# Zero products behind two projections and between the transposes ahead of the output projection, with the table load, the middle row and the flag moved

## The diff under test

Two pairs of zero products are put behind the first and the second projection (into bank 1), and three pairs around the steps `B 1` and `AX` (into bank 4). ScalarE's load of the SiLU table moves from ahead of the copy of the turned attention output to behind it. The middle row, the projected output less its mean, is made on ScalarE (input plus a negated mean) and not on VectorE; VectorE computes the negated mean for it. The reduction of the turned maximum and the flag move ahead of `Y1` on VectorE.

```diff
--- before.py
+++ after.py
@@ -69,6 +69,7 @@
 SCORE = [(0, 1), (2, 3)]
 TURNED = [4, 5]
 OUT_BANK, MISC = 6, 7
+SPARE_BANK = 1
 SCORE_PARTS = {3: [(3, 0)], 2: [(2, 0)], 1: [(1, 0), (0, BANK)]}
 SHIFTED = [4, 5, 7]
 
@@ -104,7 +105,7 @@
     def root(*rows):
         pool.extend(("LN", SLOT[t]) for t in rows)
 
-    pe += [("WARM", 10, TURNED[1]), ("WMEAN",), ("PJ", 0), ("PJ", 1), ("PJ", 2), ("XT",), ("PJ", 3), ("KT", 0), ("PJ", OWN), ("KT", 1), ("PJ", 4),
+    pe += [("WARM", 10, TURNED[1]), ("WMEAN",), ("PJ", 0), ("WARM", 2, SPARE_BANK), ("PJ", 1), ("WARM", 2, SPARE_BANK), ("PJ", 2), ("XT",), ("PJ", 3), ("KT", 0), ("PJ", OWN), ("KT", 1), ("PJ", 4),
            ("KT", 2), ("PJ", 5), ("QT", 0), ("KT", 3), ("QT", 1), ("PJ", 6), ("KT", 4), ("PJ", 7)]
     act += [("TABLE",), ("V", 0), ("KH", 0), ("XC",), ("KH", 1), ("KE", 0), ("V", 1), ("V", 2), ("KH", 2), ("V", 3), ("KE", 1), ("KH", 3), ("QH", 0), ("QH", 1),
             ("KE", 2), ("V", 4), ("QE", 0, 1), ("KE", 3), ("QE", 1, 1), ("KH", 4), ("V", 5), ("QE", 0, 0), ("QE", 3, 1), ("KH", 5), ("KH", 6),
@@ -223,10 +224,10 @@
         shifted(g, 4)
     for b in range(1, SB):
         values(1, b)
-    pe += [("B", 1), ("AX",), ("WO",)]
-    act += looks[5:7] + [("OC", 1), ("SILU",), ("AX",)] + looks[7:] + [("XU",)]
+    pe += [("WARM", 2, TURNED[0]), ("B", 1), ("WARM", 2, TURNED[0]), ("AX",), ("WARM", 2, TURNED[0]), ("WO",)]
+    act += looks[5:7] + [("OC", 1), ("AX",), ("SILU",)] + looks[7:] + [("Y_MID",), ("XU",)]
     dve += dve_looks[4:10] + [("B", 0)] + dve_looks[10:11] + [("B", 1), ("AX",)] + dve_looks[11:]
-    dve += [("MOST",), ("Y1_STATS",), ("Y_MID",), ("Y1",), ("TURNED",), ("FLAG",), ("XU",), ("X2_STATS",), ("X2",)]
+    dve += [("MOST",), ("Y1_STATS",), ("TURNED",), ("FLAG",), ("Y1",), ("XU",), ("X2_STATS",), ("X2",)]
     pe += [("WARM", 5, TURNED[0]), ("MOST",), ("WARM", 5, TURNED[0]), ("XU",), ("LARGE",)]
     pool += [("Y1",), ("X2",), ("XU",)]
     return pe, act, dve, pool
@@ -274,7 +275,7 @@
         mv = sb("mv", [P, NORMS, 2])
         rstd = sb("rstd", [P, NORMS])
         expo = sb("expo", [P, 1])
-        neg_mean = sb("neg_mean", [P, 1])
+        neg_mean = sb("neg_mean", [P, 3])
         rowmax = sb("rowmax", [P, NKV, QB])
         m_hl = sb("m_hl", [P, NKV, QB, 2], F32R)
         inv_sum = sb("inv_sum", [P, NU, QB, CG])
@@ -704,6 +705,9 @@
                 elif kind == "AX":
                     act.wait_ge(ax_done, 1)
                     nc.scalar.copy(turned_heads(at_hi, 0), attended_heads(0)).then_inc(ahi_ready, 1)
+                elif kind == "Y_MID":
+                    act.wait_ge(neg_ready, 1)
+                    nc.scalar.activation(y_mid[:], bank[3][:], ACT.Identity, bias=neg_mean[:, 0:1]).then_inc(y_mid_ready, 1)
                 elif kind == "XU":
                     act.wait_ge(x2t_done, 1)
                     nc.scalar.copy(x2T_half(x2T_hi, 0), turned_half(0)).then_inc(x2hi_ready, 1)
@@ -730,8 +734,8 @@
             hidden_high(2)
             hidden_high(3)
 
-            act.wait_ge(neg_ready, 1)
-            nc.scalar.activation(y_sb[:], y_sb[:], ACT.Identity, bias=neg_mean[:, 0:1]).then_inc(centred_ready, 1)
+            act.wait_ge(neg_ready, 2)
+            nc.scalar.activation(y_sb[:], y_sb[:], ACT.Identity, bias=neg_mean[:, FIN - ATT:FIN - ATT + 1]).then_inc(centred_ready, 1)
 
         @block.vector
         def _(dve):
@@ -744,6 +748,10 @@
                     dve.wait_ge(eps_ready, 2)
                 dve.wait_ge(stats_ready, slot + 1)
                 nc.vector.bn_aggr(mv[:, slot], stats[:, slot]).then_inc(mean_ready, 1)
+
+            def negated_mean(slot):
+                dve.wait_ge(mean_ready, slot + 1)
+                nc.vector.tensor_scalar(neg_mean[:, slot - ATT:slot - ATT + 1], mv[:, slot, 0:1], -1.0, None, ALU.mult).then_inc(neg_ready, 1)
 
             def mean_var(src, slot):
                 statistics(src, slot)
@@ -844,10 +852,7 @@
                 elif kind == "Y1_STATS":
                     dve.wait_ge(wo_done, 1)
                     mean_var(bank[3], ATT)
-                elif kind == "Y_MID":
-
-                    dve.wait_ge(mean_ready, ATT + 1)
-                    nc.vector.tensor_scalar(y_mid[:], bank[3], mv[:, ATT, 0:1], None, ALU.subtract).then_inc(y_mid_ready, 1)
+                    negated_mean(ATT)
                 elif kind == "Y1":
 
                     dve.wait_ge(rstd_ready, ATT + 1)
@@ -969,7 +974,7 @@
             mean_var(y_sb[:], FIN)
 
             dve.wait_ge(mean_ready, FIN + 1)
-            nc.vector.tensor_scalar(neg_mean[:], mv[:, FIN, 0:1], -1.0, None, ALU.mult).then_inc(neg_ready, 1)
+            negated_mean(FIN)
             dve.wait_ge(centred_ready, 1)
             dve.wait_ge(rstd_ready, FIN + 1)
             dve.wait_ge(x2s_ready, 1)
```

## The program it belongs to

```python
x = L0_attn_hidden_states                      # (1, 1024, 512)
x = x + _layernorm(_L0_attn_ref(_layernorm(x), Wq, Wk, Wv, Wo))
x = x + _layernorm(_L0_ffn_ref(_layernorm(x), gate_wq, gate_scale, up_wq, up_scale, down_wq, down_scale))

# attention
logits = jnp.einsum('bhqd,bhkd->bhqk', q, k) * scale        # causal mask, softmax
out = jnp.einsum('bhqk,bhkd->bhqd', attn, v)
return out.transpose(0, 2, 1, 3).reshape(bsz, q_len, NH * HD) @ Wo.T

# feed-forward, 512 -> 1792 -> 512
h = jax.nn.silu(gate) * up
return _dequant_linear(h, down_wq, down_scale)
```

## The kernel as it stood

| what | value |
| --- | --- |
| time, median of 3 runs | 116.21 us (115.94 to 116.46) |
| profiled execution: its time, and the span of its slowest core (7) | 115.84 us, 114.0 us |
| spans of cores 0 to 7 | 113.7, 112.8, 113.2, 112.6, 112.9, 113.5, 112.9, 114.0 us |
| mean granted TensorE clock of cores 0 to 7 | 0.98, 0.991, 0.991, 0.996, 0.989, 0.977, 0.99, 0.979 |
| core 7: busy share of PE, DVE, ACT, POOL | 88%, 71%, 53%, 29% |
| core 7: the first three projections of `PJ` (24 products) | begin at 8.60 us, 5.42 us in all |
| core 7: transfer of x transposed that the chain waits for | 11.62 to 23.23 us |
| core 7: transposes of `B 1`, then of `AX` | 75.79 to 76.42 us, 76.83 to 77.71 us |
| core 7: five zero products of 512 columns, full clock | 1.25 us |
| core 7, end of the kernel: the negated mean (L972), the centring on ScalarE (L734) | 0.17 us, 0.73 us |

### Profiler output for the unedited kernel

The page is one execution under the profiler, slowest core; times in us unless marked ns, Lnnn a source line. Parts: engine busy times, 40 slices in busy tenths (PEclk is TensorE's granted clock), DMA queues, the critical chain, the costliest instruction groups (busy, mean ns, idle before and its releaser), DMA issues.

```text
span 114.0 us, 1860 instructions; the slowest of 8 cores (112.6 to 114.0 us)
## 1 busy us (share of the span) xinstructions
PE 100.6 (88%) x604; PEld 71.4 (63%) x604; DVE 80.9 (71%) x191; ACT 60.4 (53%) x116; POOL 33.0 (29%) x68
## 2 busy tenths in 40 slices
PE   6989999999987799999999989968996999999900
PEld 2458883879853388776556765535744888898600
DVE  5017738987899889999988969988187245647362
ACT  5000224678978488898688997889001213223120
POOL 7900605885570266555404000000010300000010
PEclk9999999999999999999999999997699999999997
DMA  3699999999999999999999600000000000000002
GB/s 110 163 283 316 300 290 313 324 374 352 313 326 329 296 332 335 310 277 287 352 342 362 227 30 0 6 0 0 0 0 3 0 0 6 0 0 0 6 0 92
DMA packets 5194, 20.11 MB, mean 176 GB/s; under 512 B 832, under 2 KB 1600, under 8 KB 4288
## 3 DMA queue, kind: packets, MB, share of 16 engines
q0 software_dynamic: 720, 11.01, 29.8%
q1 hardware_dynamic: 4464, 8.97, 25.4%
HBM read 19.72 MB, written 0.26 MB: 175 GB/s over the span
## 4 chain that ended last, share of the span: by engine, by line
PE 56%; ACT 10%; DMA 10%; SPq 9%; issue 6%; DVE 4%; POOL 1%; DVEq 0%; ACTq 0%
PE bank L984 35%; PE score L984 18%; DMA xT<-x_t 10%; SPq L493 9%; PE score L1000 2%; ACT prob L687 2%; ACT kT L656 1%; DVE stats L739 1%; ACT L695 1%; PE bank L1000 1%; ACT qT L674 1%; ACT qT L679 1%; ACT v_sb L650 1%; ACT k_st L663 1%; DVE y_mid L850 1%
## 5 line engine op out<-in xcount | busy, mean ns | idle before, releaser
L807 DVE CUSTOM_DVE_ANT_0 score<-score,mask_sb 128x512 f32<-128x512 f32 (+3 forms) x32 | 25.6, 854 | 2.6 <-PE score L984 2.6
L687 ACT ACTIVATE prob<-bank 128x512 f32<-128x512 f32 (+2 forms) x40 | 20.4, 560 | 5.1 <-PE bank L984 3.9
L555 POOL TENSOR_TENSOR rstd<-mv,expo 128x1 f32<-128x1 f32 x12 | 6.9, 572 | 52.5 <-DVE mv L746 52.5
L984 PE MATMUL bank<-qT,kT 128*128 128x512 f32 (+3 forms) x64 | 16.9, 332 | 1.2 <-ACT prob L687 0.3
L984 PE MATMUL score<-kT,qT 128*128 128x512 f32 (+1 forms) x48 | 15.2, 400 | 1.0 <-ACT kT L656 0.7
L984 PE MATMUL bank<-wkv,xT 128*128 128x256 f32 x64 | 15.1, 383 | 0.8 <-DVE wkv L768 0.6
L984 PEld LDWEIGHTS bank<-qT,kT 128*128 128x128 f32 x64 | 10.6, 188 | 6.3 <-ACT prob L687 2.9
L984 PEld LDWEIGHTS bank<-wkv,xT 128*128 128x128 f32 x64 | 11.7, 190 | 2.8 <-issue 1.0
L701 ACT ACTIVATE looked<-w_gu_first 128x1024 bf16<-128x1024 f32 x9 | 9.5, 1055 | 0.4 <-DMA w_gu_first<-ffn_gu 0.3
L984 PE MATMUL bank<-no_data 128*128 128x512 bf16 x25 | 8.5, 482 | 1.1 <-POOL no_data L566 1.1
L984 PE MATMUL bank<-prob,v_sb 128*32 128x448 f32 (+7 forms) x128 | 9.2, 411 | 0.0
(11 more groups left out here) (128 smaller groups left out, 181.0 us busy)
## 6 DMA issues: line engine op xcount, KB each, us to landing
w_gu_first<-ffn_gu POOLq DMA_DIRECT2D x3, 2048.0 KB, 19.3
w_down<-ffn_down POOLq DMA_DIRECT2D x1, 3584.0 KB, 34.7
xT<-x_t SPq DMA_DIRECT2D x8, 256.0 KB, 9.3
x_sb<-x SPq DMA_DIRECT2D x8, 256.0 KB, 11.5
wq_raw<-w_q SPq DMA_DIRECT2D x1, 1024.0 KB, 9.8
wo_raw<-wo SPq DMA_DIRECT2D x1, 1024.0 KB, 10.3
w_gu_last<-ffn_gu POOLq DMA_DIRECT2D x1, 1024.0 KB, 23.7
gate_sc<-gate_scale SPq DMA_DIRECT2D x1, 896.0 KB, 21.3
```

The source lines that it names most:

```text
L555: nc.gpsimd.tensor_tensor(rstd[:, slot:slot + 1], mv[:, slot, 1:2], expo[:], ALU.pow).then_inc(rstd_ready, 1)
L687: nc.scalar.activation(prob[:, g % CG, PROB_AT[b]:PROB_AT[b + 1]], bank[SHIFTED[turn % 3]][:, ST_FIRST[b]:ST_FIRST[b] + ST_WIDTH[b]], ACT. ...
L807: op = nc.vector.tensor_tensor_reduce(sc, sc, mask_sb[:, S - width:S], 1.0, -3 * BIG, ALU.add, ALU.max, rowmax[:, g, qb:qb + 1])
L984: return nc.tensor.matmul(o, l, r, start=start, stop=stop)
```

## A guess before measuring

The bound was taken as one serial chain, attention output to feed-forward. Core 7 gains about 1.1 us, undropped cores lose about 0.65, so the slowest core falls 0.2, to 116.0 us, range 115.1 to 117.2.

## Measured

Faster: a run takes 0.73% less time than it did.

The changed kernel takes 115.33 us (median of 15 runs) against 116.21 us for the kernel before (15 runs). The ratio is 0.9927, with a 95% interval of 0.9897 to 0.9956: faster by 0.73%, about 0.85 us. Two of the 15 runs of the kernel before took 124.56 and 125.45 us, in a slower state of the chip; the ratio is formed without such runs.

What follows compares the result with a forecast made beforehand.

Steps and rivals of the forecast that it cites:

- The middle row: Making it on ScalarE with VectorE's negated mean, in place of 0.75 us on VectorE, costs 0 to 0.15 us more.
- the fall of the clock and its cure: TensorE's clock falls around 78 to 82 us on cores 0, 5, 7; three filler pairs prevent it, saving up to 2 us.
- the sum: Core 7 goes from 114.0 to about 112.9 us; cores at 112.8 to 113.2 rise about 0.65; slowest falls 0.2.
- the wait for the maximum: Before the statistics, VectorE's maximum waits for ScalarE's last two looks, delayed by the table load: 0.8 us lost on undropped cores.
- the gain at the flag: Before the first gate product, the flag made ahead of the rows shrinks TensorE's 1.10 us pause by 0.1 to 0.25.
- The early pairs: At the projections they add 0.86 us to TensorE, hidden by the wait for transposed x until 23.2 us; 0 to 0.3 leaks.
- The other side: TensorE's pause before the middle rows' transposes grows 0.8 us, its clock falls in the first gate product: about 117.4; slower 0.24.

## Afterwards

### Why the prediction was right, and which of its terms were off

The prediction was 116.0 us in a range of 115.1 to 117.2, with no change over 0.5% as the likeliest case (0.44) and faster at 0.32. The time is 115.33 us, faster by 0.73%. The direction, the fall of the clock and its cure held. Two terms of the sum were mis-sized: the wait for the maximum was put too high and the gain at the flag too low, so the forecast gain of 0.2 us came out as 0.85. The time lies 0.2 us above the lower end of a range of 2.1 us, and the case called likeliest did not come.

**The main cause.** The three pairs of zero products around the last transposes keep TensorE's clock up through the twelve output products. Before, three of eight cores had a granted clock of 0.50 there (1.2 GHz); their twelve products took 4.54 to 4.58 us against 2.98 to 3.01 on the others, and the stretch from the last value product to the first gate product took 12.0 us against 10.4. In the changed kernel all eight had 1.00 (2.4 GHz) and 10.4 to 10.6 us. With these three pairs taken out of the changed kernel four of eight cores fell again, and took 11.7 us against 10.44 in the same execution. With the three pairs alone in the kernel before, no core fell, and the stretch took 10.34 to 10.39 us. Over six profiled executions of kernels with these pairs none of 48 cores fell; over two without them 7 of 16 did. Ahead of the fall TensorE had been busy for 1.58 of the 3 us from 75 to 78 us (core 0 before); with the pairs it was busy for 2.81 of them (core 0 of the changed kernel). The Trainium skill, page "TensorE: Matmul & The Clock Gate", section "What's actually happening", says that the clock passes at half or full rate by how busy the engine has been of late; the traces agree, with 0.50 and 1.00 in the twelve output products.

Whole times say less. With the three pairs alone the ratio to the kernel before was 0.9954 (0.9912 to 0.9997) on one chip and 0.9991 (0.9909 to 1.0072) on another. On the second chip one execution of the kernel before took 114.75 us, with a mean clock of 0.984 or more on every core, and one with the three pairs alone took 114.95, with 0.987 or more. In these two executions, where by the mean clocks no core fell, the pairs bring nothing. And in the slowest of the changed kernel's 15 runs (116.50 us) core 2 had a mean clock of 0.975 and a span of 114.6 us, while the 119 other cores of these runs had 0.982 or more. The fallen cores of the kernel before had 0.977 to 0.980. No trace was kept of that run, so whether this was the same fall stays open.

**Why 1.5 us on three cores is 0.85 us of time.** The time is that of the slowest core. Before, the cores that did not fall reached up to 113.2 us (core 2) and the fallen ones 113.5 to 114.0. Take from each fallen core the 1.46 to 1.56 us by which that stretch became shorter, and they end at 112.0 to 112.4, so that core 2 is the slowest: 0.8 us less, close to the measured 0.85. This is an estimate from one execution; in single executions of the changed kernel the slowest core ended anywhere from 113.1 to 114.6 us. The prediction made just this reckoning; it went wrong in what it put on the cores that had not fallen.

**The wait for the maximum was sized at 0.8 us and is 0.3.** The prediction saw rightly that VectorE takes the maximum of the squares before the statistics, and that the moved table load holds up the last two looks. It put the new start of the statistics on core 4, which had not fallen, at 82.1 us. They came 6.45 us after the last value product, which in the execution before would be 82.15. The step that failed was where they had started before: "near 81.3" was taken from a busy share over a stretch of 2 us, together with 2.6 us for the twelve products. The chain of waits of core 4 in the kernel before shows both:

```profile
78.81 3.01 PE score L984 x12
81.82 0.02 issue
81.84 0.71 DVE stats L739
...
85.06 1.01 issue
86.07 2.09 PE bank L984 x8
```

The products took 3.01 us and the statistics began at 81.84. So the loss was 0.31 us. With the table load put back ahead of the copy, and nothing else changed, the statistics followed the last product by 0.03 to 0.04 us in place of 0.33 to 0.37, and the stretch from the last value product to the first gate product took 10.11 to 10.19 us in place of 10.43 to 10.60. That shows that this is the price of moving the load.

**The flag was sized at 0.1 to 0.25 us and gives 0.36 to 0.40.** In the changed kernel VectorE makes the flag, which picks the form of the feed-forward, ahead of the rows for it. This cut the pause between the first rounded half of the turned rows and the first gate product from 1.01 to 0.65 us on core 4 and from 1.10 to 0.70 on core 7. Core 4 in the changed kernel:

```profile
81.67 0.17 DVE w_most L885
81.85 0.62 DVE stats L743
...
82.72 0.17 DVE neg_mean L754
...
82.91 0.70 ACT y_mid L710
...
85.09 0.65 issue
85.74 2.30 PE bank L989 x9
```

The flag was ready 1.9 us before this pause began (83.23 us), where it had been 0.15 us before it, and 0.65 us of pause are left. What fills them was not taken apart. No run moved the flag alone: with the three pairs of zero products alone, and the flag where it was, the pause stayed at 1.00 us (core 5).

**The middle row held.** The row less its mean, made on ScalarE, costs 0.17 us for the negated mean and 0.70 for the row, in place of 0.76 on VectorE; from the start of the statistics to the first use of the row (core 4) it is 1.93 us and was 1.82, so 0.11 more, within the 0 to 0.15 forecast.

**The sum, with the measured terms.** On core 4, which had not fallen: +0.31 for the maximum, +0.11 for the middle row, -0.36 for the pause, together +0.06, as its stretch from the last value product to the first gate product went from 10.37 to 10.43 us; 0.65 had been forecast. On core 7, which had fallen: the statistics start 1.27 us earlier after the first output product (3.34 in place of 4.61), the middle row costs 0.11, the pause gives 0.40, together 1.56 us saved. The forecast was 1.1. It had the maximum begin 0.1 us too late and the statistics 0.2 us behind it, where they begin 0.09 behind, and it had the gain at the pause too small. (The starts are those of VectorE's timeline, where the statistics begin 0.09 us after the maximum, at 81.76 us on core 4; the chain of waits counts them from the maximum's end, at 81.85.)

**The early pairs.** The two pairs of zero products behind the first projections were forecast to cost 0 to 0.3 us, hidden by the wait for a transfer of x transposed. Two cores bear that out: one with the pairs, at full clock, still waited 0.85 us for that transfer, and one without them, whose clock was 0.92 or more, 0.87. On two other chips, where some cores had a granted clock of 0.81 in the projections, TensorE waited for no transfer on these cores when the pairs were in, and they took 25.4 to 25.7 us for all projections with the pairs and 24.5 to 25.4 without, 0.6 us more in the mean. No run shows that they bring anything.

**The other side.** The clock was to fall during the first gate product, after a pause ahead of the transposes of the middle rows that had grown by 0.8 us. The pause grew by less, from 0.1 us to 0.52 us on core 4 and 0.55 on core 7, and the clock stayed at 1.00 there on all eight cores.

**The moved table load bought nothing.** In the kernel before the load on core 7 ended at 77.22 us and the transposes whose result the copy takes at 77.27; the output products began 3.11 us after the last value product with the load on either side. The Trainium skill, page "ScalarE: Activation LUTs", section "What ACT_TABLE_LOAD costs", gives about 1283 ns for a load and about 1380 ns more for a drain. The trace agrees on the load, 1.28 us. But on core 7 of the changed kernel the load began 0.02 us after the activation ahead of it had ended, and the next activation began 1.30 us after the load did, so no such drain shows here; the measurement decides.

### What to carry to other kernels

When a stage of small dependent steps precedes a block of dense products, look at the granted clock of every core in that block, not only of the slowest: the same pauses cost some cores 1.5 us and others nothing. Zero products that end before the next operand is ready cost nothing, and 0.43 us of them in each of three pauses was enough here. The same products in a stage that TensorE itself bounds cost their time: the two pairs behind the first projections cost 0.6 us where the granted clock was 0.81. The gain is bounded by the slowest core that was never hit, so work out that core's sum from its own chain of waits, not from busy shares of a wide stretch.

### What the runs showed of the hardware that was not expected

The same instructions with the same pauses let the clock fall on some cores only: in the changed kernel without the late pairs, cores 1, 2, 6 and 7 had 0.50 and cores 0, 3, 4 and 5 had 1.00. The Trainium skill, page "TensorE: Matmul & The Clock Gate", section "What's actually happening", says that the activity is watched in windows that run freely and do not restart with the kernel. By that, which core falls would be chance; no run here shifted a core's start to see it.

The kernel is otherwise very regular. From the last projection to the last value product 43.7 to 43.9 us passed on all but three of the 64 profiled cores (44.2 to 44.4 us on these), also after a front in which the granted clock was 0.81. What differs between cores of one execution is the front, 30.9 to 32.8 us on the first chip. On core 7 it went with the end of the last transfer of x transposed, at 23.23 us in the kernel before and 24.66 in the changed one.
